# First-layer experts: tiles of 128 slots, odd tiles sharing the last pairs of each group

### Which function is being tuned?

```python
def _L0_ffn_ref(x, Wg, W1, W2, W3, b3):          # B=16 images, 1024 tokens each, D=128, F=384, E=8
    logits = jnp.einsum('bsd,de->bse', x, Wg)
    top_logits, top_idx = jax.lax.top_k(logits, 2)
    top_w = jax.nn.softmax(top_logits, axis=-1)
    C = jnp.sum(jax.nn.one_hot(top_idx, 8) * top_w[..., None], axis=-2)
    h = jnp.einsum('bsd,edf->bsef', x, W1)
    g = jnp.einsum('bsd,edf->bsef', x, W3) + b3
    act = jax.nn.silu(h) * g
    return jnp.einsum('bse,bsef,efd->bsd', C, act, W2)

# x = x + conv0(ln(x));  t = t + _L0_ffn_ref(ln(t));  x = x + conv1(ln(x));  t = t + ffn1(ln(t))
```

### Which lines change?

A group's tokens are now cut into tiles of 128 slots. Each expert's full pairs come first; an expert with an odd number of tiles puts its odd one into the last four pairs of the group, whose halves can belong to different experts. The groups have 52, 52 and 36 pairs. In the twelve last pairs a second weight load, a second set of half-width products and a second bias are used. The number of sends beside each pair is set anew, the slots are announced ahead of the owners of the pairs, and the sums of results go by eight blocks instead of four.

```diff
-G_PAIRS = tuple(-(-(n + E8 - 1) // PT) * PT for n in G_BLOCKS)
+MIXED = E8 // 2
+G_PAIRS = tuple(-(-(2 * n + E8 - 1) // (2 * PT)) * PT for n in G_BLOCKS)
-CHUNKS = (G_BLOCKS[0] + G_BLOCKS[1]) // KC
+CHUNKS = (G_BLOCKS[0] + G_BLOCKS[1]) // KB
-SENDS_BESIDE = [2 if T % 2 and T < 52 or T < 4 or T % 5 == 0 and T > 50 else 1 for T in range(104)]
+SENDS_BESIDE = [2 if T % 8 in (0, 2, 3, 5, 7) else 1 for T in range(48)] + [2 if T % 4 == 0 and T > 48 else 1 for T in range(48, 100)]
-        y_in = arena.take(KB // 2, 2, P)
+        y_in = arena.take(KB, 2, P)
-        CADENCE, START = (None, 4, 3), (None, 4, 2)
+        CADENCE, START = (None, 8, 5), (None, 4, 2)
+        CHUNK_PARTS = {8: ((0,), (1,), (2,), (3,), (4,), (5,)), 5: ((0,), (1,), (2,), (3, 4), (5,))}
+        MIXED_PAIRS = [T for T, g, n in PAIR_LIST if n >= G_PAIRS[g] - MIXED]
+        w13_landed = {T: 32 * (T // PT + 1 + sum(M <= T and M % PT == T % PT for M in MIXED_PAIRS)) for T in range(NP)}
...
+            def load_other(T):
+                e = sp.value_load(other_expert.bitcast(I32)[0:1, T:T + 1], min_val=0, max_val=E8 - 1)
+                for n, src in enumerate((moe_w1, moe_w3)):
+                    sp.dma_start(other_weights(T)[:, n, :], src[bass.ds(e, 1)].rearrange("e d f -> d (e f)")
+                                 ).then_inc(sem(f"w13_in{T % PT}"), 16)
...
             for T, g, n in PAIR_LIST[PT:]:
+                if T - 1 in MIXED_PAIRS:
+                    sp.wait_ge(sem("g_end"), T - PT + 1)
+                    load_other(T - 1)
                 if g and n == 0:
                     all_sent(g + 1)
-                    sp.wait_ge(sem("slots_ready"), g + 1)
+                    sp.wait_ge(sem("owners_ready"), g + 1)
...
+            def products(T, dst, n, c):
+                u, p, at = T % 2, T % PT, slice(P * c, P * c + P)
+                if T not in MIXED_PAIRS:
+                    return t.matmul(dst, w13[:, p, n, at], tok_t[u], start=True, stop=True)
+                t.matmul(dst[:, 0:P], w13[:, p, n, at], tok_t[u][:, 0:P], start=True, stop=True)
+                return t.matmul(dst[:, P:PAIR], other_weights(T)[:, n, at], tok_t[u][:, P:PAIR], start=True, stop=True)
...
             def pair_tiles(T, n):
-                e = dve.value_load(pair_expert.bitcast(I32)[0:1, T:T + 1], min_val=0, max_val=E8 - 1)
+                spans = [(slice(0, PAIR), dve.value_load(pair_expert.bitcast(I32)[0:1, T:T + 1], min_val=0, max_val=E8 - 1))]
+                if T in MIXED_PAIRS:
+                    e = dve.value_load(other_expert.bitcast(I32)[0:1, T:T + 1], min_val=0, max_val=E8 - 1)
+                    spans = [(slice(0, P), spans[0][1]), (slice(P, PAIR), e)]
...
+                    for at, e in spans:
+                        last = v.scalar_tensor_tensor(out=act_h[u][:, c, at], in0=g_ps[c][:, at],
+                                                      scalar=b3_s[:, bass.ds(e, 1), c:c + 1].rearrange("p a c -> p (a c)"),
+                                                      in1=act_h[u][:, c, at], op0=ALU.add, op1=ALU.mult)
...
             def chunk_sum(n, part):
-                o, blocks = sums[0], KC
+                o, blocks = sums[0], KB
```

More of the change, by code:

```diff
@@ L143 @@
 SENDS_AHEAD = 8
-FILLS_BESIDE = range(6, 46, 4)
+FILLS_BESIDE = range(6, 42, 4)
 ROUTED = (4, 7)
@@ L147 @@
 IN_BURSTS = 9
-SENDS_BESIDE = [2 if T % 2 and T < 52 or T < 4 or T % 5 == 0 and T > 50 else 1 for T in range(104)]
+SENDS_BESIDE = [2 if T % 8 in (0, 2, 3, 5, 7) else 1 for T in range(48)] + [2 if T % 4 == 0 and T > 48 else 1 for T in range(48, 100)]
 FLAGS = RING // 2
 assert 8 * len(FILLS_BESIDE) == 2 * G_PAIRS[2]
-assert all(n % PT == 0 for n in G_PAIRS) and KC == 4
+assert all(n % PT == 0 for n in G_PAIRS)
 TOKENS = B * HW
@@ L214, in metaformer @@
         own = arena.take(2 * max(G_PAIRS))
+        other_expert = arena.take(NP)
+        odd, odds, limit, jump = (arena.take(E8) for _ in range(4))
+        mixed = [arena.take(2 * MIXED) for _ in range(4)]
         fill = arena.take(ROW_W)
@@ L274, in metaformer @@
         conv_b = arena.take(P)
+        late = arena.at
+        w13_other = [arena.take(2, F0) for _ in range(3)]
+        assert arena.at <= arena.words
+        arena.at = late
         lane_no = arena.take(P)
@@ L289, in metaformer @@
         arena.at = routing
-        y_in = arena.take(KB // 2, 2, P)
+        y_in = arena.take(KB, 2, P)
+        assert arena.at <= phase
         arena.at = phase
@@ L351, in metaformer, with other_weights @@
         PAIR_LIST = [(P_FIRST[g] + n, g, n) for g in range(GROUPS) for n in range(G_PAIRS[g])]
-        CADENCE, START = (None, 4, 3), (None, 4, 2)
-        CHUNK_AT = {P_FIRST[g] + START[g] + CADENCE[g] * n: G_FIRST[g - 1] // KC + n
-                    for g in (1, 2) for n in range(G_BLOCKS[g - 1] // KC)}
+        CADENCE, START = (None, 8, 5), (None, 4, 2)
+        CHUNK_AT = {P_FIRST[g] + START[g] + CADENCE[g] * n: G_FIRST[g - 1] // KB + n
+                    for g in (1, 2) for n in range(G_BLOCKS[g - 1] // KB)}
+        CHUNK_PARTS = {8: ((0,), (1,), (2,), (3,), (4,), (5,)), 5: ((0,), (1,), (2,), (3, 4), (5,))}
+        NORM_AT = {at + len(CHUNK_PARTS[8 if at < P_FIRST[2] else 5]) + k: (c, KB * c + 2 * k, k == KB // 2 - 1)
+                   for at, c in CHUNK_AT.items() for k in range(KB // 2)}
+        assert len(NORM_AT) == KB // 2 * CHUNKS and max(NORM_AT) < NP
+        MIXED_PAIRS = [T for T, g, n in PAIR_LIST if n >= G_PAIRS[g] - MIXED]
+        w13_landed = {T: 32 * (T // PT + 1 + sum(M <= T and M % PT == T % PT for M in MIXED_PAIRS)) for T in range(NP)}
+        def other_weights(T):
+            return w13_other[MIXED_PAIRS.index(T) % 3]
         inverse, next_place = gp[1][:, 0:E8 * CT], zp[0][:, 0:E8 * CT]
@@ L482, in _ @@
             sp.wait_ge(sem("g2r_in"), 256 * PAIRS)
-            sp.wait_ge(sem("slots_ready"), 1)
+            sp.wait_ge(sem("owners_ready"), 1)
             load_weights(0)
@@ L509, in _ @@
                         sp.wait_ge(sem("x2_ready"), c)
-                    if c * KC in G_FIRST:
+                    if c * KB in G_FIRST:
                         for q in range(RING):
@@ L513, in _ @@
                     load_results([y_in], "y_in0", c, 0)
+            sp.wait_ge(sem("g_end"), NP - PT + 1)
+            load_other(NP - 1)
             for q in range(RING):
@@ L520, in _ @@
                     sp.wait_ge(sem("x2_ready"), CHUNKS + n - 1)
-                load_results(y_in8, f"y_in{n % 2}", CHUNKS // 2 + n, n % 2)
+                load_results(y_in8, f"y_in{n % 2}", CHUNKS + n, n % 2)
             sp.wait_ge(sem("taps_out"), 16 * IMG)
@@ L589, in _ @@
             g.iota(tile_no, pattern=[[1, max(G_PAIRS)]], base=0, channel_multiplier=0, **exact)
+            g.iota(mixed[0], pattern=[[-1, 2 * MIXED]], base=2 * MIXED - 1, channel_multiplier=0, **exact)
             link(g.iota(tap_sign.bitcast(I32), pattern=[[1, P]], base=0, channel_multiplier=1))
@@ L895, in raise_pair @@
                 pe.wait_ge(sem("tok_t_ready"), T + 1)
-                pe.wait_ge(sem(f"w13_in{p}"), 32 * (T // PT + 1))
+                pe.wait_ge(sem(f"w13_in{p}"), w13_landed[T])
                 if T:
@@ L899, in raise_pair @@
                 for c in range(FC0):
-                    m = t.matmul(h_ps[c], w13[:, p, 0, P * c:P * c + P], tok_t[u], start=True, stop=True)
+                    m = products(T, h_ps[c], 0, c)
                     if c >= 1:
@@ L909, in gate @@
                         pe.wait_ge(sem("act_ready"), FC0 * (T - 1) + c + 1)
-                    t.matmul(g_ps[c], w13[:, p, 1, P * c:P * c + P], tok_t[u], start=True, stop=True
-                             ).then_inc(sem("g_done" if c < FC0 - 1 else "g_end"), 1)
+                    products(T, g_ps[c], 1, c).then_inc(sem("g_done" if c < FC0 - 1 else "g_end"), 1)
             def down(T):
                 u = T % 2
-                e = pe.value_load(pair_expert.bitcast(I32)[0:1, T:T + 1], min_val=0, max_val=E8 - 1)
+                experts = [pe.value_load(pair_expert.bitcast(I32)[0:1, T:T + 1], min_val=0, max_val=E8 - 1)] * 2
+                if T in MIXED_PAIRS:
+                    experts[1] = pe.value_load(other_expert.bitcast(I32)[0:1, T:T + 1], min_val=0, max_val=E8 - 1)
                 pe.wait_ge(sem("act_ready"), FC0 * (T + 1))
@@ L922, in down @@
                         m = t.matmul(y_ps[u][:, P * q:P * q + P], act_h[u][:, c, P * q:P * q + P],
-                                     m2_s[:, bass.ds(e, 1), c, :], start=(c == 0), stop=(c == FC0 - 1))
+                                     m2_s[:, bass.ds(experts[q], 1), c, :], start=(c == 0), stop=(c == FC0 - 1))
                 m.then_inc(sem("y_done"), 1)
@@ L947, in _ @@
                 if n == 0:
-                    pe.wait_ge(sem("slots_ready"), g + 1)
+                    pe.wait_ge(sem("owners_ready"), g + 1)
                 if T in LAST_TURN or T == LAST_RANKS:
@@ L1273, in _ @@
                     weights(2)
[L1274 to L1281, removed]
```

(67 more changed lines are left out.)

### What did one profiled run look like?

How to read it: one execution, slowest core, us unless ns; L and a number is a source line. 1 busy time by engine, 2 the same in 40 slices (tenths; PEclk the granted TensorE clock), 3 DMA queues, 4 the chain that set the end, 5 groups by cost and what they waited for, 6 DMA issues and landing times.

```text
span 2026.0 us, 35885 instructions
## 1 busy us (share of the span) xinstructions
PE 1696.1 (84%) x10285; PEld 1464.5 (72%) x10285; DVE 1186.8 (59%) x4520; ACT 783.2 (39%) x1711; POOL 897.2 (44%) x939
## 2 busy tenths in 40 slices
PE   6898898889999998999999964885497887777744
PEld 5787787778888987999998854885395555555532
DVE  4377578767667444777768866569893211111158
ACT  4323333233344443555555532012394333333312
POOL 3000001673377777777754450000005777777720
PEclk8999999899999999999999986998698989999965
DMA  4267545853788865767656645652101222222168
GB/s 148 63 118 116 107 87 116 166 116 95 175 199 197 212 183 151 215 206 214 206 180 184 187 134 127 129 140 87 44 2 41 64 65 66 65 63 65 53 226 287
DMA packets 263910, 268.42 MB, mean 132 GB/s; under 512 B 69460, under 2 KB 232079, under 8 KB 262588
## 3 DMA queue, kind: packets, MB, share of 16 engines
q1 hardware_dynamic: 201532, 198.41, 38.7%
q0 software_dynamic: 28416, 55.89, 9.1%
q10 hardware_dynamic: 33792, 12.06, 2.2%
HBM read 167.37 MB, written 89.67 MB: 127 GB/s over the span
## 4 chain that ended last, share of the span: by engine, by line
PE 50%; DVE 16%; POOL 15%; issue 10%; DMA 4%; ACT 2%; DVEq 2%; SPq 1%; POOLq 0%; ACTq 0%
PE zp L758 10%; POOL results L714 6%; POOL arena L700 6%; PE tp L900 6%; PE tp L910 4%; PE gp L1079 4%; PE gp L922 3%; PE zp L922 3%; PE tp L838 2%; PE zp L910 2%; DVE arena L1710 1%; PE zp L762 1%; PE gp L854 1%; DVE arena L1916 1%; PE zp L1050 1%
## 5 line engine op out<-in xcount | busy, mean ns | idle before, releaser
L636 POOL DMA_INDIRECT slots<-arena x256 | 255.1, 996 | 461.8 <-issue 437.3
L668 POOL DMA_INDIRECT results<-arena x304 | 304.3, 1001 | 161.8 <-DVE arena L1695 82.1
L700 POOL DMA_INDIRECT arena<-table,arena x160 | 153.3, 958 | 350.1 <-DVE arena L1872 301.6
L758 PE MATMUL zp<-arena 128*128 128x256 f32 x1024 | 236.2, 384 | 10.3 <-ACT arena L1134 10.0
L900 PE MATMUL tp<-arena 128*128 128x256 f32 x912 | 222.1, 380 | 0.7 <-issue 0.7
L758 PEld LDWEIGHTS zp<-arena 128*128 128x128 f32 x1024 | 193.6, 192 | 37.4 <-ACT arena L1134 11.7
L1221 ACT ACTIVATE arena<-tp 128x512 f32<-128x512 f32 x152 | 90.9, 598 | 268.6 <-PE tp L900 266.3
L1710 DVE SCALAR_TENSOR_TENSOR arena<-tp,arena 128x256 f32<-128x256 f32 x304 | 134.7, 481 | 99.3 <-PE tp L910 70.7
L1334 ACT ACTIVATE arena<-tp,arena 128x512 f32<-128x512 f32 x160 | 109.9, 687 | 179.1 <-PE tp L1063 179.0
L714 POOL DMA_INDIRECT results<-arena x160 | 156.7, 980 | 49.8 <-issue 48.1
L1897 DVE TENSOR_TENSOR arena<-zp,arena 128x512 f32<-128x512 f32 x40 | 27.7, 692 | 252.6 <-PE zp L1050 252.6
(11 more groups left out here) (289 smaller groups left out, 3160.4 us busy)
## 6 DMA issues: line engine op xcount, KB each, us to landing
arena<-in_L_ffn_W SPq DMA_DIRECT2D x304, 192.0 KB
arena<-results SPq DMA_DIRECT2D x56, 512.0 KB, 5.0
arena<-slots SPq DMA_DIRECT2D x152, 134.0 KB
arena<-taps SPq DMA_DIRECT2D x64, 224.0 KB, 4.6
table<-arena SPq DMA_DIRECT2D x4, 2144.0 KB
arena<-in_x SPq DMA_DIRECT2D x8, 1024.0 KB, 10.7
arena<-arena SPq DMA_DIRECT2D x128, 64.0 KB
arena<-in_x SPq DMA_DIRECT2D x16, 512.0 KB
```

The source lines that it names most:

```text
L636: g.indirect_dma_start(slots[r], bass.IndirectOffsetOnAxis(ap=slot[:, k, blk:blk + 1].bitcast(U32), axis=0), rows[:, blk, :], None, bounds ...
L668: g.indirect_dma_start(results, bass.IndirectOffsetOnAxis(ap=row_at[:, q:q + 1].bitcast(U32), axis=0), y_tiles[:, q, :], None, bounds_chec ...
L700: g.indirect_dma_start(quad_in[m][:, q, :], None, table, bass.IndirectOffsetOnAxis(ap=token_at[:, tile:tile + 1].bitcast(U32), axis=0)).th ...
L758: t.matmul(dst, wg[:, j, k, :], xs[c][:, :, k, 0:P], start=(k == 0), stop=False)
```

### What were the times without the change?

| | before |
|---|---|
| time, median of 3 runs | 2027.75 us (2021.53 to 2030.13) |
| profiled execution: its time | 2027.71 us |
| profiled execution: span | 2026.0 us |
| TensorE matmul busy | 1696.1 us (84%) |
| VectorE busy | 1186.8 us (59%) |
| ScalarE busy | 783.2 us (39%) |
| GpSimd busy | 897.2 us (44%) |
| chain that ended last: PE, DVE, POOL, issue | 50%, 16%, 15%, 10% |

### Faster or slower?

The edit saved 1.6% of the run time.

The changed kernel took 1995.52 us (median of four runs, 1990.26 to 1998.65) beside 2024.88 us of the kernel before: a ratio of 0.9843, 95% interval 0.9823 to 0.9864. The profiled execution took 1995.8 us with a span of 1994.0 us, 32.0 us less than the span before.

A forecast was written before the change was run, and what follows sets the result against it. The prediction took TensorE to bound the expert stage: 49.8 us saved, less 9 (group 1 stall), 3 (group 2) and 2 (shared pairs), gives 36 us, so 1992 us, with 1979 to 2004 us in 8 of 10 cases.

The forecast's parts named there:

- twelve pairs of 4.15 us fewer: Expert stage: TensorE runs without a gap, so twelve pairs fewer take away 49.8 us of work that sets the end.
- GpSimd gives 9 us back at the boundary of group 1: Before group 1's load: TensorE arrives 16.6 us earlier, the last send only 7.6 us, so 9 us more of stall.
- The last send of group 1 comes 7.6 us earlier: GpSimd ahead of group 1's last send: 172 issues instead of 178, six fewer at 1.27 us, so 7.6 us earlier.
- 0 to 6 us at group 2, 3 taken: Until group 2's last send: GpSimd's 168 issues take 213 to 218 us against TensorE's 216 us; 3 us lost.
- A shared pair costs TensorE almost nothing, 2 us for all twelve: Shared pairs: two 128-column products cost about one of 256; with VectorE products and second weight loads, 2 us for all.
- The sums by eight relieve VectorE, which isn't the limit: Result sums: going by eight blocks relieves VectorE, which is not the limit; no time was counted for it.
- The rival, second weights too late, 2040 us: Shared pairs: second weights arrive late, each pair takes twice 4.15 us, ending at 2040 us; chance of slower 0.02.

### Why was the prediction right, and which of its steps were wrong?

The predicted time was 1992 us and the measured one is 1995.5 us, within the range of 1979 to 2004. The main cause was named rightly: the expert stage is bound by TensorE, and there are twelve pairs of 4.15 us fewer. With 152 pairs put back into the changed kernel it took 2024.1 us, 0.9988 of the kernel before; with 140 it took 0.9843 of it. Of the 49.8 us some 29 to 32 arrive at the end. That the total came so close is partly luck: the sum lacks two terms of opposite sign, the longer routing and the sums by eight. In what follows, the tokens pass the experts in three groups (0 to 2), a group is loaded only when GpSimd's last send into it has landed, and time "over the pace" is what TensorE takes above 4.15 us a pair. Point by point:

- *GpSimd gives 9 us back at the boundary of group 1, as TensorE comes there 16.6 us earlier and the last send only 7.6 us.* The mechanism was right (the 783.58 us that the prediction calls the landing of this send is its start; it landed 2.3 us later): with 16 of GpSimd's sends left out, the time over the pace at this boundary fell from 16.6 to 0.35 us and the kernel to 1978.4 us. The stall grew by 7.3 us, near the 9 us forecast. From its first send of group 1 in the burst ahead of the scatters to the last one, GpSimd took 244.8 us in place of 251.2 us, 6.4 us less where 7.6 us were forecast. TensorE gained 13.4 us on the way to the boundary and not 16.6, as it ran 3.2 us further over its pace in group 0: VectorE works out the slots of the last group there, by the longer steps too.
- *The last send of group 1 comes 7.6 us earlier.* This step failed: it started at 785.90 us, 2.3 us later than before (783.58 us). The sum had no term for the convolution stage, as if the new routing cost nothing there. GpSimd's burst began at 541.14 us in place of 532.38 us, and the experts' first products at 549.07 us in place of 540.60 us; both moved alike, so the late start left the stall as it was and went to the end. In the changed kernel VectorE takes 12.6 us for the slots and owners of group 0, 7.35 us before, inside a visit of the convolution stage (its work on one pair of images), and the scaling of the next images stands behind it in program order, with TensorE waiting for it. The 12.6 us hold 50 instructions in place of 24, most of the new ones on 8 to 52 elements per partition, at some 0.2 us each. With the old routing of group 0 put back alone the kernel took 1986.3 us, 7 to 9 us less than the changed one, of the 49.8 us that the twelve pairs take away. The Trainium skill, page "VectorE: DVE Perf Modes", section "TRN2 errata — SBUF-src ops pay a fixed extra latency per instruction", gives a float32 addition of two tensors a time of (N + 151)/0.96 ns for N elements per partition; the trace agrees for other operations of the same instruction, with 0.17 us for a subtraction of 8 elements and 0.56 us for a comparison of 384.
- *0 to 6 us at group 2, 3 taken.* Mis-sized within its range: 5.65 us. GpSimd took 221 us for the 168 issues between the two last sends, 1.32 us each, above the 1.27 to 1.30 us assumed.
- *A shared pair costs TensorE almost nothing, 2 us for all twelve.* It was up to 0.09 us a pair, by estimate 1 us in all. Twelve half-width instructions took 1.34 us where six whole ones took 1.30 us, and the second weights were there in time.
- *The sums by eight relieve VectorE, which isn't the limit.* This step failed. In group 2 of the kernel before, every third pair took 0.3 to 0.9 us more than 4.15 us, 5.5 us in all; the sums by eight alone, put into the kernel before, brought 0.9972 of its time, 5.6 us. VectorE's mean share was below TensorE's, but with the sums by four it had 178 and 182 instructions in the two stretches of 50 us from 1050 to 1150 us, 156 with the sums by eight, and between 1010 and 1170 us it had 85 us of the chain that ended last. TensorE's 49.66 and 49.35 us of work in these stretches of the kernel before already showed that it did not run without a gap there.
- *The rival, second weights too late, 2040 us.* It did not happen: away from the stalls shared pairs take 4.19 to 4.24 us, and the stall at group 1 went with sixteen sends left out while the second weights stayed.

So the total came close because two missed terms, the routing of 7 to 9 us and the sums of some 5.6 us, have opposite signs.

### What carries over to other kernels?

When a bound stage gets shorter, ask what must be delivered into it and at what rate: here GpSimd's issues per group hardly changed, so each boundary gave part of the gain back. Price the bookkeeping that a denser packing needs in the stage in which it stands, and ask which work stands behind it there: 5.25 us more on VectorE, in front of what TensorE waited for, cost this kernel 7 to 9 us. A mean busy share below that of the limiting engine does not say that an engine is off the path: look at the pace of single pairs.

### What did the runs show of the hardware that was not expected?

- GpSimd's indirect DMAs are limited by issue, not by the transfer: each holds the engine for 0.98 us with 0.30 us ahead of the next, in every kernel here, while a send lands 2.34 us after its start and the next is issued meanwhile. The Trainium skill, page "Perfetto Trace Analysis", section "DMA Instruction — SWDGE (GPSIMD)", says that the end that the profiler shows for such an instruction is that of writing descriptors, not that of moving data; the trace agrees, by the 0.98 us of the instruction beside the 2.34 us to its landing.
- 5.25 us more of VectorE work in one visit of the convolution stage (its work on one pair of images) lengthened that visit: it took 63.6 to 66.2 us in the three traces with the short routing, 70.4 to 71.1 us in the three with the long one. Behind the long routing TensorE idled for 6.2 to 7.5 us at a stretch, behind the short one for 2.6 to 2.8 us. Within that stretch its granted clock fell from 2.4 to 1.2 GHz, for 6.8 to 10.2 us in all three traces with the long routing, and for 6.8 us in one of the three with the short one, the kernel before. The same work took 66.2 us in that one and 63.6 us in the two others, so such a fall of 6.8 us costs some 2.6 us by estimate.
